# First queries and keys loaded from ScalarE's queue, the first four sine products on VectorE

**Profiler page.** The page is one execution under the profiler, slowest core; times in us unless marked ns, Lnnn a source line. Parts: engine busy times, 40 slices in busy tenths (PEclk is TensorE's granted clock), DMA queues, the critical chain, the costliest instruction groups (busy, mean ns, idle before and its releaser), DMA issues.

```text
span 2887.4 us, 51320 instructions
## 1 busy us (share of the span) xinstructions
PE 2815.5 (98%) x17542; PEld 1579.7 (55%) x17542; DVE 2294.9 (79%) x2612; ACT 1467.3 (51%) x1844; POOL 2406.5 (83%) x1201
## 2 busy tenths in 40 slices
PE   7998999899999999999999999999999999999998
PEld 6444555455555555555555555555555555555554
DVE  7557788878888887788878888888888888888885
ACT  1577788564444444444444444444444444444443
POOL 2753444389999999999999999999999999999996
PEclk9999999899999999999999999999999999999999
DMA  9777777721112111112111211111111211121100
GB/s 364 284 285 242 249 252 245 247 58 32 52 29 55 34 50 40 45 33 51 39 46 32 52 38 47 36 48 42 43 42 42 47 38 47 38 49 35 48 12 24
DMA packets 132928, 252.17 MB, mean 87 GB/s; under 512 B 17177, under 2 KB 71321, under 8 KB 126754
## 3 DMA queue, kind: packets, MB, share of 16 engines
q1 hardware_dynamic: 124194, 221.29, 25.2%
q0 software_dynamic: 6144, 16.79, 1.9%
q10 hardware_dynamic: 2304, 10.49, 0.9%
HBM read 131.05 MB, written 117.44 MB: 86 GB/s over the span
## 4 chain that ended last, share of the span: by engine, by line
PE 92%; DVE 2%; ACT 2%; issue 2%; DMA 1%; SPq 0%; POOL 0%; ACTq 0%; DVEq 0%; POOLq 0%
PE s_bank L1034 30%; PE s_bank L1015 25%; PE a_bank L999 8%; PE s_bank L1021 8%; PE s_bank L1072 4%; PE s_bank L720 4%; PE a_bank L705 3%; PE s_bank L546 2%; PE s_bank L736 2%; PE s_bank L1046 2%; PE s_bank L526 1%; DMA y_rows<-work 1%; DVE maxes L1138 1%; ACT probs L1110 1%; ACT acc L1116 1%
## 5 line engine op out<-in xcount | busy, mean ns | idle before, releaser
L1274 POOL TENSOR_TENSOR sums<-sums,probs 128x1024 f32<-128x1024 f32 x699 | 1771.6, 2534 | 67.0 <-POOL sums L1274 0.9
L1138 DVE TENSOR_REDUCE maxes<-a_bank 128x2 f32<-128x1024 f32 x1024 | 1203.1, 1226 | 142.8 <-PE a_bank L999 142.6
L1110 ACT ACTIVATE probs<-s_bank 128x1024 f32<-128x1024 f32 x1024 | 1050.4, 1027 | 202.3 <-PE s_bank L1021 93.5
L1034 PE MATMUL s_bank<-probs,v_sb 128*64 128x512 f32 x4096 | 925.1, 594 | 0.3 <-ACT probs L1110 0.3
L1034 PEld LDWEIGHTS s_bank<-probs,v_sb 128*64 128x64 f32 x4096 | 286.3, 137 | 509.0 <-issue 478.4
L1120 ACT ACTIVATE o_raw<-s_bank 128x512 f32<-128x512 f32 x64 | 38.3, 598 | 1000.5 <-PE s_bank L1034 1000.5
L1021 PE MATMUL s_bank<-row_max,ones_row 64*128 64x512 f32 x2048 | 405.9, 391 | 0.0
L810 POOL TENSOR_TENSOR by_sin<-turned,sin_sb 128x512 f32<-128x512 f32 x128 | 163.0, 1274 | 215.0 <-ACT turned L751 214.2
L1015 PE MATMUL s_bank<-q_hl,k_first 64*128 64x512 f32 x2304 | 336.9, 397 | 1.5 <-ACT o_raw L1120 1.4
L1015 PE MATMUL s_bank<-q_hl,k_second 64*128 64x512 f32 x2304 | 335.6, 396 | 2.0 <-ACT probs L1110 1.9
L1015 PEld LDWEIGHTS s_bank<-q_hl,k_first 64*128 64x128 f32 x2304 | 193.6, 185 | 84.9 <-ACT probs L1110 60.9
(11 more groups left out here) (127 smaller groups left out, 2938.5 us busy)
## 6 DMA issues: line engine op xcount, KB each, us to landing
qk_scratch<-hi SPq DMA_DIRECT2D x128, 256.0 KB, 2.2
qk_scratch<-lo SPq DMA_DIRECT2D x128, 256.0 KB, 2.1
q_hl<-qk_scratch SPq DMA_DIRECT2D x192, 128.0 KB, 2.6
v_scratch<-v_half SPq DMA_DIRECT2D x16, 1024.0 KB, 4.6
k_first<-qk_scratch SPq DMA_DIRECT2D x32, 512.0 KB, 7.7
v_sb<-v_scratch SPq DMA_DIRECT2D x64, 256.0 KB, 11.4
k_second<-qk_scratch SPq DMA_DIRECT2D x32, 512.0 KB, 8.8
slot_rows<-zeros ACTq DMA_DIRECT2D x16, 640.0 KB, 10.3
```

The costliest lines, as they stand in the source:

```text
L1034: mm = nc.tensor.matmul(own(c, 0)[DH * u:DH * (u + 1), 0, :], v_sb[w][:, u, s, :], probs[:, 2 * s + u, :], start=(s == 0), stop=(s == KT - 1))
L1110: nc.scalar.activation(probs[:, 2 * s:2 * s + 2, :], own(c, s)[:, :, :], ACT.Exp, scale=SCALE).then_inc(exp_done, 1)
L1138: nc.vector.tensor_reduce(maxes[:, :, s // 4, s % 4:s % 4 + 1], a_bank[s % 2][:, :, :], AX.X, ALU.max).then_inc(max_done, 1)
L1274: nc.gpsimd.tensor_tensor(total[:, :, :], probs[:, 0:2, :] if n == 1 else total[:, :, :], term, ALU.add).then_inc(add_done, 1)
```

**Old kernel.**

| what | value |
| --- | --- |
| time, median of 3 runs | 2889.39 us (2885.75 to 2890.43) |
| time of the profiled execution | 2889.58 us |
| its span | 2887.4 us |
| TensorE (PE) busy | 2815.5 us, 98% |
| VectorE (DVE) busy | 2294.9 us, 79% |
| ScalarE (ACT) busy | 1467.3 us, 51% |
| GpSimd (POOL) busy | 2406.5 us, 83% |
| granted TensorE clock, mean | 0.991 |

**Computes.**

```python
x = L0_attn_x                                     # 2 x 2048 x 256
xn = layernorm(x)
# attention branch, 16 heads of 64
h = (xn - mu) * rsqrt(var + LN_EPS) * ln_scale + ln_bias
c_q, c_kv = h @ w_down_q.T, h @ w_down_kv.T       # 128 wide
q, k, v = c_q @ w_up_q.T, c_kv @ w_up_k.T, c_kv @ w_up_v.T
q, k = [e*cos - o*sin, e*sin + o*cos] of q and of k
attn = softmax(q k / 8);  out = (attn v) @ w_out.T + xn
# experts branch, top 2 of 16
gate, up = split(xn @ w_gate_up[e]);  y = (silu(gate) * up) @ w_down[e]
x = x + out + sum(routing_weight * y)
```

**Modification.** The four quarters of queries and keys are no longer issued by SyncE, between its stores, but by ScalarE, from ScalarE's own DMA queue. They were issued in pairs (128 KB and 512 KB back to back) at every sixth step from step 20; now one of the eight loads is issued at every third step. ScalarE also makes the wait for the stores that they read. The sine products of steps 0 to 3 move from GpSimd to VectorE, where each stands right ahead of `lo` of the step before; a second semaphore counts them.

```diff
@@ -586,6 +586,8 @@
     BANKS = 3
     QUARTER = 4
     EARLY_AT = FIRST + 16
+    EARLY_BY = 3
+    BY_VECTOR = 4
     AHEAD = 4
     with ExitStack() as ctx:
         m = Memory(nc, ctx, whole)
@@ -608,6 +610,7 @@
         flip_done = m.sem("flip_done")
         cos_done = m.sem("cos_done")
         sin_done = m.sem("sin_done")
+        sin_first = m.sem("sin_first")
         rot_done = m.sem("rot_done")
         hi_done = m.sem("hi_done")
         lo_done = done.lo_done
@@ -666,13 +669,6 @@
                     sp.dma_start(qk_scratch[pair][:, 2 * part, at], hi[(s - 1) % DEEP][:, :].bitcast(F32)).then_inc(stored[(s - 1) % DEEP], 16)
                     sp.wait_ge(lo_done, s)
                     sp.dma_start(qk_scratch[pair][:, 2 * part + 1, at], lo[(s - 1) % DEEP][:, :].bitcast(F32)).then_inc(stored[(s - 1) % DEEP], 16)
-                if s == EARLY_AT:
-                    for u in range(DEEP):
-                        sp.wait_ge(stored[u], 32 * (8 // DEEP))
-                if s >= EARLY_AT and (s - EARLY_AT) % 6 == 0 and s < EARLY_AT + 6 * len(QUARTERS):
-                    to, rows_of = QUARTERS[(s - EARLY_AT) // 6]
-                    sp.dma_start(q_first[to, :, :].bitcast(F32), qk_scratch[0][rows_of, 0:2, 0:CH]).then_inc(q_early, 16)
-                    sp.dma_start(k_first[to, :, :].bitcast(F32), qk_scratch[0][rows_of, 2:4, :]).then_inc(k_early, 16)
                 if f is not None and 0 <= f - 4:
                     sp.wait_ge(y_set, f - 3)
                     sp.dma_start(y_rows.rearrange("(t p) d -> t p d", p=P)[f - 4], y[f % 2][:, :]).then_inc(y_kept[f % 2], 16)
@@ -740,12 +736,32 @@
 
             each(step)
 
+        def sine_done(eng, count):
+
+            if count > BY_VECTOR:
+                eng.wait_ge(sin_done, count - BY_VECTOR)
+            else:
+                need(eng, sin_first, count)
+
         @block.scalar
         def _(act):
+            def load_first(n):
+
+                to, rows_of = QUARTERS[n // 2]
+                if n % 2 == 0:
+                    act.dma_start(q_first[to, :, :].bitcast(F32), qk_scratch[0][rows_of, 0:2, 0:CH]).then_inc(q_early, 16)
+                else:
+                    act.dma_start(k_first[to, :, :].bitcast(F32), qk_scratch[0][rows_of, 2:4, :]).then_inc(k_early, 16)
+
             def step(s, f):
+                n, late = divmod(s - EARLY_AT, EARLY_BY)
+                if late == 0 and 0 <= n < 2 * len(QUARTERS):
+                    for u in range(DEEP):
+                        act.wait_ge(stored[u], 32 * (8 // DEEP))
+                    load_first(n)
                 if s < STEPS:
                     act.wait_ge(pr_done, s + 1)
-                    need(act, sin_done, s - 1)
+                    sine_done(act, s - 1)
                     for half in range(2):
                         to, at = slice(P // 2 * half, P // 2 * (half + 1)), slice(P // 2 * (1 - half), P // 2 * (2 - half))
                         nc.scalar.activation(turned[s % 2][to, :], pr_bank[s % BANKS][at, :], ACT.Copy).then_inc(flip_done, 1)
@@ -777,9 +793,14 @@
 
         @block.vector
         def _(dve):
+            def sine(s):
+
+                need(dve, rot_done, s - 1)
+                nc.vector.tensor_tensor(by_sin[s % 2][:, :], turned[s % 2][:, :], sin_sb[:, place(s)[2]], ALU.mult).then_inc(sin_first, 1)
+
             def step(s, f):
                 if 0 <= s - 1 < STEPS:
-                    dve.wait_ge(sin_done, s)
+                    sine_done(dve, s)
                     dve.wait_ge(cos_done, s)
                     bank = pr_bank[(s - 1) % BANKS]
                     nc.vector.tensor_tensor(bank[:, :], bank[:, :], by_sin[(s - 1) % 2][:, :], ALU.add).then_inc(rot_done, 1)
@@ -790,7 +811,11 @@
                 if s < STEPS:
                     dve.wait_ge(flip_done, 2 * (s + 1))
                     nc.vector.tensor_tensor(pr_bank[s % BANKS][:, :], pr_bank[s % BANKS][:, :], cos_sb[:, place(s)[2]], ALU.mult).then_inc(cos_done, 1)
+                    if s == 0:
+                        sine(s)
                 if 0 <= s - 1 < STEPS:
+                    if s < BY_VECTOR:
+                        sine(s)
                     v = (s - 1) % DEEP
                     dve.wait_ge(hi_done, s)
                     need(dve, stored[v], 32 * ((s - 1) // DEEP))
@@ -804,7 +829,7 @@
 
         @block.gpsimd
         def _(pool):
-            for s in range(STEPS):
+            for s in range(BY_VECTOR, STEPS):
                 pool.wait_ge(flip_done, 2 * (s + 1))
                 need(pool, rot_done, s - 1)
                 nc.gpsimd.tensor_tensor(by_sin[s % 2][:, :], turned[s % 2][:, :], sin_sb[:, place(s)[2]], ALU.mult).then_inc(sin_done, 1)
```

**After the run.** Run time stayed within half a per cent, down by 0.32%.

| | before | after |
| --- | --- | --- |
| median of 10 runs | 2885.98 us (2881.87 to 2890.43) | 2877.81 us (2871.41 to 2881.80) |
| profiled execution, its span | 2889.58 us, 2887.4 us | 2874.82 us, 2873.0 us |
| ratio of the times | | 0.9968, 95% interval 0.9961 to 0.9976 |
| stage of experts and rotary | 379.0 us | 370.0 us |

By the ratio the change makes the kernel 0.32% faster, which is 9.2 us with an interval of 6.9 to 11.3 us; the medians lie 8.2 us apart. The three runs that stood ahead of the prediction had a median of 2889.39 us; ten put the same kernel 3.4 us lower.

The account below looks back on a forecast made before the run. TensorE was taken to set the pace, losing time to ScalarE's waits for stores of y. Gain 8 - 0.5 - 0.3, or 7 us, gave 2882 us, with 2878 to 2887 us in 8 cases of 10.

Parts of the forecast that it names:

- TensorE sets the pace: Experts and rotary stage: TensorE busy 219.64 of 220 us from 320 to 540 us, so time lost there is lost for good.
- the loss is ScalarE's wait for the stores of y: From 215 to 320 us: ScalarE waits 23.7 us for stores of y, at most 5.3 us at once; TensorE loses 9.5 us.
- the loss comes from the order in SyncE's queue: During quarter loads: a store of y behind a 512 KB load lands 7.2 us after issue; ScalarE waits 5.28 us.
- a queue of their own for the loads takes it away: Quarter loads: in another queue, stores no longer stand behind them, only share DMA engines; most waits fall below 2 us.
- 9.3 us were lost and 8 would come back: From 215 to 320 us, while quarters load: 8 of the 9.3 us TensorE loses were expected back.
- waits below 2 us do no harm: ScalarE's waits for stores of y: those of at most 2.0 us later cost TensorE next to nothing.
- the sine products bring nothing and cost 0.5 us: First `hi` waits for stores of v until 168.43 us, so no gain; VectorE's two products delay next projections some 0.5 us.
- ScalarE pays at most 0.5 us for its eight issues: ScalarE's load issues: eight of about 0.45 us each, with room at 84% busy; cost nothing to 0.5 us.
- could be held at each of them by a loaded queue: ScalarE held 2 us per load issue: 9 us stay, some 8 added, 2897 us; slower by over 0.2%: chance 0.04.

**Why the forecast gain came, and by another way.**

The main cause of the gain is the moment at which the loads are issued, not the queue that they are in. Tiles of the experts come in two of every three steps, so two stores of y follow each other by 2.5 us and then there is a step without one. ScalarE wants the buffer of the first of the two again about 2.0 us after its store is issued, that of the second about 4.8 us after it. Before, SyncE issued a 512 KB load ahead of the first: one such store took 7.2 us, ScalarE stood for 5.28 us, and its waits at the four 512 KB loads were of 4.4 to 5.3 us. ScalarE reaches its place in the program so that the load is issued beside the second, from 1.0 us behind it to 0.2 us ahead of it: a store 0.18 us behind its load took 6.8 us, and the wait was 2.0 us. With the loads left in SyncE's queue, one in three steps as in the change, and only issued at that moment, the stage of experts and rotary took 366.2 us; one in three steps at SyncE's own moment 375.9 us. In ScalarE's queue, at ScalarE's moment and without the sine products, it took 367.7 us. The kernel before took 379.0 us, the changed kernel 370.0 and 367.8 us in two executions. Spreading the loads is the smaller part: 3.1 us in SyncE's queue, and 4.6 us in ScalarE's (372.3 us in pairs, 367.7 us spread), beside a spread of 2.2 us.

- *That TensorE sets the pace, that the loss is ScalarE's wait for the stores of y, and that it can be had back*: right. With four buffers for y and nothing else changed, the stage took 364.7 us, although the stores landed as late as before.
- *That the loss comes from the order in SyncE's queue, and that a queue of their own for the loads takes it away*: this step failed. A store issued 0.18 us behind a load in the other queue still needed 6.8 us, and at the same moment the other queue brought nothing: 367.7 us beside 366.2. That ScalarE's moment is also a better one was in no step of the forecast, so most of the gain came by luck. The Trainium skill says in "DMA: Bandwidth & Descriptors", section "Issuing engines are not separate DMA queues", that transfers started by different engines run on the same 16 DMA engines and interleave. The trace agrees: by that rule a second queue does not keep a store clear of a load, and the one of 6.8 us was not.
- *That 9.3 us were lost and 8 would come back*: the loss was mis-sized. It was read from TensorE's busy time, 95.5 of 105 us. Counted in matmuls, 322 beside the 369 of the kernel with four buffers, it is 13.4 us. From the first projection of the fourth pair of heads to that of the ninth the kernel before took 129.8 us, the change 120.5 us (118.6 us in a second execution) and four buffers 115.9 us: 13.9 us were lost, 9.3 us (11.2 us) came back, 4.6 us (2.7 us) stayed. Two errors nearly cancel: of a larger loss a smaller share came back, two thirds to four fifths. That the gain is near the forecast is luck in this too.
- *That waits below 2 us do no harm*: doubtful in this stretch. The changed kernel's waits are all of 2.2 us or less, 14.8 us in all, and 4.6 us are still lost beside four buffers; in the second execution 11.8 us of waits, at most 2.0 us, stand beside 2.7 us lost. That these waits are the whole of it was not tested. Late in the stage it holds: from the ninth pair to attention the kernel before, with its short waits, took 182.7 us, four buffers 182.3 us. From 320 to 540 us its waits are 11.6 us in 220 us, here 14.8 us in 110; why they cost more here was not followed up.
- *That the sine products bring nothing and cost 0.5 us*: the first half is right. Alone they gave a ratio of 0.9999 (0.9990 to 1.0009) and a stage of 379.0 us. The first `hi` waited for the stores of v before and after. The cost, forecast as 0.5 us, is below what the runs resolve.
- *That ScalarE pays at most 0.5 us for its eight issues, and could be held at each of them by a loaded queue*: it was not held. The eight issues took 0.33 to 0.38 us each; what they cost TensorE was not measured apart. It was SyncE that was held: some 3 us behind each 512 KB load in ScalarE's queue one of its issues took 1.1 to 1.7 us, where 0.3 to 0.5 us is usual.
- *The time*: 2882 us with a low end of 2878 us, measured 2877.81 us, 0.2 us below that end. Of the 4.2 us between forecast and measurement, 3.4 are the start: 2889.39 us was the median of three runs, and ten gave 2885.98. The other 0.8 us is the size of the gain, 7.4 us by the forecast's figures and 8.2 us between the medians.

The whole change beside the loads alone showed a stage 2.3 us longer, which is no more than spread: the same program took 370.0 and 367.8 us.

**What to carry to other kernels.**

When a large transfer delays small ones, ask first which small one is issued beside it and how soon its buffer is wanted again. A store that landed after 5.0 us cost 3.2 us of waiting where its buffer was wanted 1.9 us after the issue, and one that landed after 5.6 us cost 0.8 us where it was wanted after 4.9 us; moving the issue was worth 9.7 us of the stage, and another queue at the better moment nothing. More buffers are the surer way, where there is room: with four for y in place of two nobody waited for a store, and the stage was the shortest.

TensorE's loss in a stretch is better read from its instructions, or its weight loads, beside a stretch without stalls than from its busy time: 322 matmuls beside 369 gave 13.4 us, the idle time 9.5 us.

**What the runs showed of the hardware.**

A second queue gave no relief to a 128 KB store beside a 512 KB load. Undisturbed such a store landed after 2.0 us at best. The four stores right behind the spread loads in SyncE's queue, at ScalarE's moment, took 4.7 to 5.6 us. With the loads in the other queue, in two traces of the changed kernel and one with the loads alone moved, the stores issued from 0.7 us ahead of the load to 0.3 us behind it took 5.0 to 6.8 us (nine of twelve), and the three that were issued 0.8 to 1.1 us ahead of it took 2.7 to 2.8 us.

Behind a 512 KB load in one queue, issues from the other took longer. In all five traces with the loads in ScalarE's queue, 1.6 to 3.9 us after each such load one of SyncE's issues took 1.0 to 3.0 us, most often that of a `lo`. With the loads spread in SyncE's own queue none took over 0.95 us there. With the loads a step later in ScalarE's queue, the waits of 2.7 and 3.3 us, two of its three longest, came from stores that landed after only 3.0 us but were issued 2.3 and 2.6 us after the copy of their y, behind such an issue.

TensorE's busy time showed less of the loss than its instructions did. In the kernel before, from 215 to 320 us, TensorE was busy for 91% of the stretch and did 87% of the matmuls of the kernel with four buffers. Its weight loads, 51.4 us beside 59.7 us, show 86%. The Trainium skill says in "Perfetto Trace Analysis", section "Identifying the Most-Contended Engine", that matmul busy time is a poor measure of how close a kernel is to roofline, because matmuls are pipelined, and names the busy time of the weight loads as a better one. These three shares agree with that.
